# An audio tower on eight cores: frames loaded once and turned by TensorE, Wqkv in a buffer of its own

## The chip, the cores and the metric

The kernel runs on the eight cores of one Trainium2 chip. Each core takes 16 of the 128 sequences; the weights go to every core, and the cores exchange nothing. The metric is the time of one execution on the device in microseconds (us), that of the slowest core. The profile is of one execution, on its slowest core. Engines are PE (TensorE, matmuls), DVE (VectorE), ACT (ScalarE), POOL (GpSimd) and SP, whose queue issues the loads and stores.

## The reference, cut to what matters

```python
# x: (128, 375, 64) float32; 16 frames of 64 features make a token: 23 tokens of 1024 a sequence
x = x[:, :23 * 16].reshape(128, 23, 1024)
h = layer_norm(layer_norm(x, g1, b1) @ W + b, g2, b2)      # W: 1024 x 512
n = layernorm(h)
Q, K, V = rope(n @ Wq + bq), rope(n @ Wk + bk), n @ Wv + bv # 16 heads of 32 in 4 groups
h = h + softmax(mask(Q K^T * 32 ** -0.5)) V @ Wo + bo
soft = sigmoid(pweight) - sigmoid(nweight)                 # 512 x 512 x 4 each
weight = einsum('oin,n->oi', soft, exps * sigmoid(mask_weight)) * scale
h = h + layernorm(h) @ weight.T + ffn_bias                 # ffn_bias: a quantised sum of bias bits
```

## The kernel before, in words

A core has 368 tokens (`TOK`), cut into three tiles of tokens, `TILES`: number 0 is the short one (tokens 256 to 367, 112 of them), 1 is tokens 128 to 255, 2 is tokens 0 to 127. The 1024 features are eight blocks of 128, k = 0 to 7. All large products are made of three float32r matmuls each: every operand is split into a high part (rounded by ACT: `x_high`, `w_high`, `h_high`, `wqkv_high`) and a low part (the difference, by DVE, `x_low` and so on; `w_low` of k = 1, 3, 5 is POOL's).

**First product.** `x_product(j, k)` adds tokens of tile j times block k of W into the bank `acc[j]`. It needs x with the features on the partitions. The kernel before gets the frames from memory twice: turned by the host (`x_turned_in`, 1472 KB, read by `x_high` and `x_low` from `x_stage`), and by rows (`x_rows_in`, 1472 KB, into `row_stage`), on which DVE makes each token's mean and variance (`statistics("x", j)`, `aggregate`). The first layer norm is folded in behind the product: `fold_columns` (DVE) and `fold_roots` (POOL) make three columns a token, `fold_turn` (PE) turns them, `fold_out` and `sums_out` (ACT) bring them and the sums out of PSUM, and `y_fold(j)` (PE, 19 rows deep) adds the correction to tile j. `add_fold` adds the parts for tile 0.

**From y to the projections.** DVE and POOL do two norms for each tile: `statistics("y", j)`, `aggregate`, `add_eps`, POOL's `inverse_root`, `y_centre(j)` with the rows of `rows_all`, `y_scale(j)`, and the same statistics for h. ACT normalises, PE turns the tile (`h_turn`), ACT and DVE split it (`h_high`, `h_low`). `project(n)`, n = 0 (keys), 1 to 4 (queries), 5 (values), wants all three tiles and its piece of Wqkv split (`wqkv_low(0)` to `(2)`, two blocks each); ACT brings block n out (`evacuate(n)`), and DVE and POOL turn it by its angles (`rope_swap`, `rope_sine`, `rope_cosine`, `rope_keys` at L987, `rope_queries`). Scores of four sequences at a time, softmax, values, the product with Wo, the last norm and the feed-forward follow; the change leaves them as they are.

**The feed-forward's weights** are computed on the side: pweight and nweight, 8192 KB, come in eight units of 1024 KB (two loads each, `load_unit(u)` at L251), ACT takes tanh of each half in place (`unit_tanhs(u, a)`), and PE sums the bits (`unit_product(u)`) into `unit_bank`. The units go round three slots: `unit_stage`, `x_stage` and `row_stage`. Unit 1 waits for the last x_low, unit 2 for the statistics of x, later ones for the unit_product that frees their slot. Wqkv is loaded over W's buffer `w_stage` once W is split; Wo over it again once Wqkv is split.

**Order.** The list of each engine is written out by hand, and an engine takes its list in order: an instruction that waits for a semaphore holds up all behind it. All loads go through SP's one queue in the order of the calls. ACT's list has `unit_tanhs(3, 0)` and `(3, 1)` just ahead of `evacuate(0)`. DVE's list has the x_low, w_low and the statistics of x mixed as the diff shows, and `statistics("y", 2)` ahead of `y_centre(1)`.

## Time and profile before

| | before |
|---|---|
| median of the runs shown | 113.8 us (2 runs: 111.84 and 115.76) |
| the profiled execution | 112.01 us |
| its span, slowest core | 110.2 us (cores 106.1 to 110.2) |
| busy: PE, PE weight loads, DVE, ACT, POOL | 87.2, 61.9, 70.0, 52.6, 38.2 us |
| read from memory, written | 16.98 MB, 0.75 MB |

Busy time is that of the whole span. Matmuls are pipelined and their ends are modelled, so PE's busy time does not say that it runs at its peak, and from one matmul to the next the difference of the starts is the time to go by. The span is counted from the first instruction to the last.

### The profile page before, as it was taken

How to read it: one execution, taken by the hardware profiler on the slowest of the kernel's cores; microseconds unless marked ns; L12 is line 12 of the kernel's file. 1: busy time of each engine (PE TensorE's matmuls, PEld its weight loads, DVE VectorE, ACT ScalarE, POOL GpSimd, SP SyncE). 2: the span in 40 equal slices, each digit the busy share in tenths (PEclk: the TensorE clock that was granted, in tenths of full speed). 3: DMA queues.
4: the chain of work that ended last, by engine and by line, in shares of the span. 5: the costliest groups of instructions: out<-in, count | busy, mean ns of one | idle time of the engine just before them, and what ended most of it. 6: DMA issues, size and time to landing. Idle time of an engine off the chain costs nothing.

```text
span 110.2 us, 1663 instructions; the slowest of 8 cores (106.1 to 110.2 us)
## 1 busy us (share of the span) xinstructions
PE 87.2 (79%) x564; PEld 61.9 (56%) x564; DVE 70.0 (64%) x153; ACT 52.6 (48%) x81; POOL 38.2 (35%) x53
## 2 busy tenths in 40 slices
PE   6928999989997085299999808976469999939990
PEld 3324777755442042239889508845464768737890
DVE  0045627988918986596489998766984071784341
ACT  4048633343070996983385492299495021253200
POOL 7904044050010353910342430643656004209500
PEclk9995589999999955555999995999955899999999
DMA  2969999999999999967999348000000000000222
GB/s 71 175 206 246 323 224 358 339 274 251 240 295 284 264 264 255 347 230 178 204 301 330 139 95 287 7 0 0 0 0 0 6 0 0 0 3 0 83 95 95
DMA packets 14474, 17.84 MB, mean 162 GB/s; under 512 B 1185, under 2 KB 12193, under 8 KB 14466
## 3 DMA queue, kind: packets, MB, share of 16 engines
q1 hardware_dynamic: 14466, 17.74, 56.1%
q8 instruction: 4, 0.07, 0.2%
q14 instruction: 4, 0.03, 0.1%
HBM read 16.98 MB, written 0.75 MB: 161 GB/s over the span
## 4 chain that ended last, share of the span: by engine, by line
PE 35%; DVE 18%; SPq 15%; DMA 14%; issue 8%; ACT 5%; POOL 3%; DVEq 0%; POOLq 0%; ACTq 0%
DMA rows_all<-in_rows 14%; SPq L251 6%; PE acc L323 6%; PE acc L325 5%; PE acc L324 4%; PE unit_bank L480 4%; PE o_bank L426 4%; SPq L231 3%; PE s_bank L414 3%; ACT v_diag L627 2%; DVE k_diag L987 2%; SPq L230 2%; DVE h L940 2%; PE s_bank L323 2%; PE s_bank L325 2%
## 5 line engine op out<-in xcount | busy, mean ns | idle before, releaser
L323 PE MATMUL acc<-weights,acts 128*128 128x512 f32 (+3 forms) x40 | 17.4, 435 | 2.6 <-DVE weights L922 2.0
L324 PE MATMUL acc<-weights,acts 128*128 128x512 f32 (+3 forms) x40 | 16.7, 418 | 0.0
L325 PE MATMUL acc<-weights,acts 128*128 128x512 f32 (+3 forms) x40 | 16.7, 416 | 0.0
L323 PEld LDWEIGHTS acc<-weights,acts 128*128 128x128 f32 (+2 forms) x40 | 8.2, 206 | 8.7 <-DVE acts L929 4.1
L929 DVE SCALAR_TENSOR_TENSOR acts<-x_stage,columns,acts 128x368 fp32r<-128x368 f32 x8 | 5.1, 673 | 8.1 <-ACT acts L571 8.1
L769 POOL TENSOR_TENSOR qkv<-qkv,tables 128x368 f32<-128x368 f32 x5 | 5.3, 1057 | 12.8 <-DVE swapped L972 12.8
L325 PEld LDWEIGHTS acc<-weights,acts 128*128 128x128 f32 (+2 forms) x40 | 8.2, 205 | 2.0
L324 PEld LDWEIGHTS acc<-weights,acts 128*128 128x128 f32 (+2 forms) x40 | 8.2, 205 | 1.7
L323 PE MATMUL acc<-hT_hi,wqkv_hi 128*128 128x368 f32 x24 | 8.9, 372 | 0.1
L373 PE MATMUL turn_bank<-ident,norm 128*128 128x128 f32 (+1 forms) x12 | 3.2, 419 | 6.9 <-issue 3.6
L426 PE MATMUL o_bank<-v_diag,probT 128*128 128x128 f32 x32 | 5.4, 321 | 4.0 <-DVE probT L1022 2.3
L324 PE MATMUL acc<-hT_lo,wqkv_hi 128*128 128x368 f32 x24 | 8.4, 352 | 0.0
L325 PE MATMUL acc<-hT_hi,wqkv_lo 128*128 128x368 f32 x24 | 8.4, 351 | 0.0
L594 ACT ACTIVATE unit_stage<-unit_stage 128x1024 f32<-128x1024 f32 x6 | 6.2, 1050 | 3.5 <-DMA unit_stage<-in_ffn_units 3.4
L426 PEld LDWEIGHTS o_bank<-v_diag,probT 128*128 128x128 f32 x32 | 4.8, 225 | 5.0 <-DVE probT L1022 4.9
L594 ACT ACTIVATE x_stage<-x_stage 128x1024 f32<-128x1024 f32 x6 | 6.0, 1045 | 3.3 <-DMA x_stage<-in_ffn_units 3.3
L922 DVE TENSOR_TENSOR weights<-w_stage,weights 128x512 fp32r<-128x512 f32 (+1 forms) x7 | 5.8, 836 | 2.7 <-ACT weights L575 2.7
L575 ACT ACTIVATE weights<-w_stage 128x512 fp32r<-128x512 f32 x8 | 4.8, 622 | 5.4 <-DMA w_stage<-in_W 5.4
L414 PE MATMUL s_bank<-k_diag,qkv 128*32 128x92 f32 x128 | 4.4, 302 | 3.5 <-DVE qkv L992 3.5
L763 POOL TENSOR_TENSOR weights<-w_stage,weights 128x512 fp32r<-128x512 f32 x3 | 3.9, 1301 | 9.1 <-ACT weights L575 9.1
L373 PEld LDWEIGHTS turn_bank<-ident,norm 128*128 128x128 f32 (+1 forms) x12 | 2.1, 218 | 8.6 <-issue 8.6
L785 POOL TENSOR_TENSOR acts<-oT,acts 128x368 fp32r<-128x368 f32 x4 | 3.6, 901 | 9.4 <-ACT acts L643 9.4
(137 smaller groups left out, 200.8 us busy)
## 6 DMA issues: line engine op xcount, KB each, us to landing
unit_stage<-in_ffn_units SPq DMA_DIRECT2D x6, 512.0 KB, 9.3
x_stage<-in_ffn_units SPq DMA_DIRECT2D x6, 512.0 KB, 7.2
row_stage<-in_ffn_units SPq DMA_DIRECT2D x4, 512.0 KB, 8.2
w_stage<-in_W SPq DMA_DIRECT2D x3, 512.0 KB, 10.7
w_stage<-in_Wqkv SPq DMA_DIRECT2D x3, 512.0 KB, 9.7
x_stage<-in_x_turned SPq DMA_DIRECT2D x3, 368.0 KB, 8.2
row_stage<-in_x_rows SPq DMA_DIRECT2D x2, 512.0 KB, 11.9
w_stage<-in_Wo SPq DMA_DIRECT2D x1, 1024.0 KB, 8.5
```

The lines of the kernel that those rows point to most:

```text
L251: sp.dma_start(unit_bits[u % UNIT_SLOTS][:, a], rows[a]).then_inc(unit_here[u], 16)
L323: nc.tensor.matmul(bank, lh, rh, start=first, stop=False)
L324: nc.tensor.matmul(bank, lh, rl, start=False, stop=False)
L325: return nc.tensor.matmul(bank, ll, rh, start=False, stop=last)
L373: mm = nc.tensor.transpose(turn_bank[:, k * P:k * P + m], norm1[0:m, j % 2, k * P:(k + 1) * P], ident[0:m, 0:m])
L414: mm = nc.tensor.matmul(heads[quadrant(s), :, e, 0:SEQ], qkv[:, 1 + e, tok:tok + Q], k_diag[:, :, tok:tok + SEQ], start=True, stop=True)
L426: mm = nc.tensor.matmul(o_bank[:, g * P:(g + 1) * P], probT[:, c % 2, g * PER:(g + 1) * PER, :].rearrange("p a q -> p (a q)"), v_diag[:, c ...
L575: nc.scalar.activation(w_hi[:, k, :], w_raw[:, k, :], ACT.Copy).then_inc(w_hi_s, 1)
L594: nc.scalar.activation(t, t, ACT.Tanh, scale=0.5).then_inc(unit_tanh, 1)
L769: nc.gpsimd.tensor_tensor(v, v, table(cos, OWN), ALU.mult).then_inc(rope_cos, 1)
L922: return nc.vector.tensor_tensor(dst, src, hi.bitcast(F32), ALU.subtract)
L929: nc.vector.scalar_tensor_tensor(out=x_lo[:, k, 0:TOK], in0=x_raw[:, k, :], scalar=extra[:, k, 0:1], in1=x_hi[:, k, 0:TOK].bitcast(F32), o ...
```

## The change

Frames are loaded once, by rows, in three column groups (`X_GROUPS`: blocks 0 and 1, 2 and 3, 4 to 7), the two long tiles together (`load_long`) and the short one (`load_short`). `x_turn(k)` has PE transpose block k of the three tiles into one of four banks, and `x_high` and `x_low` read it there; a bank is used again once the x_low that read it is done. Wqkv has its own buffer, `wqkv_stage`, and is loaded without a wait. The units go round four slots: `unit_stage`, `row_stage`, the upper half of `w_stage`, and `wqkv_stage`. The first units' waits, the order of all loads and of the work of PE, ACT and DVE change. In the diff cut below, lines that only rename are left out.

```diff
-UNIT_SLOTS = 3
+UNIT_SLOTS = 4
-X_GROUPS = [(0, 1), (1, 1), (2, 2), (4, 2), (6, 2)]
+W_GROUPS = [(0, 1), (1, 1), (2, 2), (4, 2), (6, 2)]
+X_GROUPS = [(0, 2), (2, 2), (4, 4)]
...
-        slots = [unit_stage, x_stage, row_stage]
+        slots = [unit_stage, row_stage, w_stage[:, KH * HID:], wqkv_stage]
...
-        f_diag = x_stage[:, 2 * UNIT:2 * UNIT + KH * P].rearrange("p (k q) -> p k q", q=P)
+        f_diag = row_stage[:, 2 * UNIT:2 * UNIT + KH * P].rearrange("p (k q) -> p k q", q=P)
...
+        x_bank = [turn_bank, s_bank[1], unit_bank, o_bank]
...
+            def load_long(i):
+                cols = slice(X_GROUPS[i][0] * P, sum(X_GROUPS[i]) * P)
+                sp.dma_start(x_rows[:, 0:2, cols], x_rows_in[0:2 * P, cols].rearrange("(j p) d -> p j d", p=P)).then_inc(x_long_here[i], 16)
+
+            def load_short(i):
+                cols = slice(X_GROUPS[i][0] * P, sum(X_GROUPS[i]) * P)
+                sp.dma_start(x_tile(0)[:, cols], x_rows_in[2 * P:TOK, cols]).then_inc(x_short_here[i], 16)
 
             def load_wqkv(i):
-
-                w_split(sp, 2 * i + 1)
                 sp.dma_start(wqkv_raw[i], Wqkv[:, i * PIECE:(i + 1) * PIECE].rearrange("(k p) n -> p k n", p=P)).then_inc(wqkv_here[i], 16)
 
             def load_unit(u):
                 if u == 1:
-                    sp.wait_ge(x_lo_s, KX)
+                    sp.wait_ge(x_turned, KX)
+                    sp.wait_ge(moments["x"], NT)
                 elif u == 2:
-                    sp.wait_ge(moments["x"], NT)
+                    w_split(sp, KX - 1)
+                elif u == 3:
+                    sp.wait_ge(wqkv_lo_s, WQKV_PIECES)
                 elif u >= UNIT_SLOTS:
                     sp.wait_ge(unit_acc, u - UNIT_SLOTS + 1)
...
             def load_wo():
-                sp.wait_ge(wqkv_lo_s, WQKV_PIECES)
+                w_split(sp, KX - 1)
...
-            load_frames(0)
+            load_long(0)
             load_columns()
-            load_frames(1)
-            load_frames(2)
+            load_w(0)
+            load_short(0)
+            load_w(1)
+            load_long(1)
+            load_short(1)
+            load_w(2)
             load_gates()
-            load_frames(3)
-            load_rows(0)
-            load_rows(1)
-            load_rows(2)
-            load_frames(4)
+            load_long(2)
+            load_short(2)
+            load_w(3)
+            load_w(4)
+            load_b()
+            load_wqkv(0)
+            load_wqkv(1)
             load_qkv_bias()
             load_tables()
-            load_b()
+            load_row_vectors()
             load_unit(0)
-            load_row_vectors()
+            load_wqkv(2)
             load_unit(1)
             load_unit(2)
-            load_wqkv(1)
-            load_wqkv(0)
-            load_wqkv(2)
+            load_wo()
             load_unit(3)
             load_unit(4)
             load_unit(5)
-            load_wo()
...
+            def x_turn(k):
+                pe.wait_ge(ident_set, 1)
+                pe.wait_ge(x_long_here[group_of(X_GROUPS, k)], 16)
+                pe.wait_ge(x_short_here[group_of(X_GROUPS, k)], 16)
+                if k >= len(x_bank):
+                    pe.wait_ge(x_lo_s, k - len(x_bank) + 1)
+                for j in range(NT):
+                    t, m = TILES[j]
+                    mm = nc.tensor.transpose(x_bank[k % len(x_bank)][:, t:t + m], x_tile(j)[:, k * P:(k + 1) * P], ident[0:m, 0:m])
+                mm.then_inc(x_turned, 1)
...
             warm_up()
+            x_turn(0)
+            x_turn(1)
             x_product(1, 0)
             x_product(2, 0)
+            x_product(0, 0)
+            x_turn(2)
             x_product(1, 1)
-            x_product(0, 0)
             x_product(2, 1)
             x_product(0, 1)
+            x_turn(3)
             x_product(1, 2)
             x_product(2, 2)
             x_product(0, 2)
+            x_turn(4)
             x_product(1, 3)
             x_product(2, 3)
-            x_product(2, 4)
             x_product(0, 3)
-            x_product(2, 5)
+            x_turn(5)
+            x_product(0, 4)
+            x_turn(6)
+            x_product(0, 5)
+            x_turn(7)
             x_product(1, 4)
-            x_product(0, 4)
-            x_product(0, 5)
+            x_product(0, 6)
+            fold_turn()
+            x_product(0, 7)
             x_product(1, 5)
-            fold_turn()
-            x_product(0, 6)
-            x_product(0, 7)
             x_product(1, 6)
             y_fold(0)
+            x_product(1, 7)
+            x_product(2, 4)
+            x_product(2, 5)
+            y_fold(1)
             x_product(2, 6)
-            x_product(1, 7)
-            y_fold(1)
             x_product(2, 7)
-            spread_f_bias()
+            unit_product(0)
             y_fold(2)
-            unit_product(0)
             h_turn(0)
...
             project(1)
+            spread_f_bias()
             unit_product(3)
...
             x_high(7)
-            w_high(6)
             w_high(7)
+            wqkv_high(0)
             fold_out()
+            wqkv_high(1)
             sums_out()
             unit_tanhs(0, 0)
             unit_tanhs(0, 1)
+            wqkv_high(2)
             unit_tanhs(1, 0)
+            h_normalise(0)
             unit_tanhs(1, 1)
-            h_normalise(0)
-            unit_tanhs(2, 0)
             h_high(0)
-            unit_tanhs(2, 1)
             h_normalise(1)
-            wqkv_high(0)
             wf_high(0)
             h_high(1)
             h_normalise(2)
-            wqkv_high(1)
+            unit_tanhs(2, 0)
             h_high(2)
+            unit_tanhs(2, 1)
             unit_tanhs(3, 0)
-            wqkv_high(2)
             unit_tanhs(3, 1)
             evacuate(0)
...
             x_low(2)
+            w_low(2)
             x_low(3)
             gates_of_bits()
-            w_low(2)
             x_low(4)
             w_low(4)
             statistics("x", 0)
             x_low(5)
             statistics("x", 1)
             aggregate("x", 0)
+            x_low(6)
             statistics("x", 2)
+            w_low(6)
             aggregate("x", 1)
             aggregate("x", 2)
             fold_columns()
-            x_low(6)
             x_low(7)
-            w_low(6)
             w_low(7)
             gates_on_rows()
-            ffn_bias()
+            wqkv_low(0)
             add_fold()
...
             wf_low(0)
-            wqkv_low(0)
+            wqkv_low(1)
             h_low(2)
-            wqkv_low(1)
             wqkv_low(2)
+            ffn_bias()
             rope_swap(0)
```

## Rows read from the trace of the kernel before

**Rows 1.** Spans of the cores: the slowest one.

```profile
core 4: 110.2 us, clock 0.861
```

**Rows 2.** Chain of waits of core 4: start us, us, what.

```profile
18.04 15.30 DMA rows_all<-in_rows
...
85.52 0.43 PE acc L324
...
87.33 0.23 PE acc L324
...
101.61 0.43 PE turn_bank L448 x4
```

**Rows 3.** Windows: length; busy PE, PE loads, DVE, ACT, POOL; granted clock; DMA share; GB/s.

```profile
7.50:14.70 7.20, 6.62 (x15) 4.70 (x16) 3.93 (x8) 4.07 (x8) 1.94 (x2) 0.53 1.00 287
...
23.50:36.20 12.70, 11.07 (x50) 5.29 (x48) 9.04 (x28) 4.19 (x7) 1.23 (x2) 1.00 0.94 270
```

**Rows 4.** Timeline of DVE.

```profile
13.02 0.69 DVE L922 TENSOR_TENSOR weights<-w_stage,weights 128x512 fp32r<-128x512 f32 x1
...
17.65 1.28 DVE L886 BATCH_NORM_STATS2 stats<-row_stage 112x6 f32<-112x512 f32 x2 [0.56 <-DMA row_stage<-in_x_rows]
18.85 0.59 DVE L929 SCALAR_TENSOR_TENSOR acts<-x_stage,columns,acts 128x368 fp32r<-128x368 f32 x1
...
22.39 1.11 DVE L929 SCALAR_TENSOR_TENSOR acts<-x_stage,columns,acts 128x368 fp32r<-128x368 f32 x2
...
36.24 0.67 DVE L886 BATCH_NORM_STATS2 stats<-acc 128x6 f32<-128x512 f32 x1
...
48.98 2.34 DVE L922 TENSOR_TENSOR wqkv_lo<-w_stage,wqkv_hi 128x1024 fp32r<-128x1024 f32 x2
...
55.90 2.83 DVE L987 TENSOR_TENSOR k_diag<-qkv,swapped 32x368 f32<-32x368 f32 x4
```

**Rows 5.** Timeline of PE: start us, us, engine, line, operation, out<-in.

```profile
7.53 0.51 PE L323 MATMUL acc<-weights,acts 128*128 128x512 f32 x1 [2.02 <-DVE weights L922]
...
24.34 0.82 PE L350 MATMUL turn_bank<-ident,fold 128*32 128x128 f32 x6 [0.45 <-POOL fold L751]
...
33.14 1.12 PE L361 MATMUL acc<-norm 19*128 19x512 f32 x2
34.19 1.07 PE L480 MATMUL unit_bank<-unit_stage,gate_sums 128*32 128x256 f32 x16
```

**Rows 6.** Timeline of ACT.

```profile
5.55 0.59 ACT L571 ACTIVATE acts<-x_stage,columns 128x368 fp32r<-128x368 f32 x1
...
43.23 1.06 ACT L588 ACTIVATE wqkv_hi<-w_stage 128x1024 fp32r<-128x1024 f32 x1 [0.86 <-DMA w_stage<-in_Wqkv]
...
52.82 0.57 ACT L619 ACTIVATE qkv<-acc,qkv_bias 128x368 f32<-128x368 f32 x1 [2.14 <-PE acc L325]
```

**Rows 7.** DMA issues in three windows: count, KB each, median us to landing.

```profile
x_stage<-in_x_turned SPq DMA_DIRECT2D x1, 184.0 KB, 3.9
...
w_stage<-in_W SPq DMA_DIRECT2D x1, 512.0 KB, 14.1
...
x_stage<-in_ffn_units SPq DMA_DIRECT2D x2, 512.0 KB, 5.2
```

**Rows 8.** Timeline of SP's queue: the second frames' piece and unit 7.

```profile
2.12 0.43 SPq L230 DMA_DIRECT2D x_stage<-in_x_turned  x1
...
63.05 0.92 SPq L251 DMA_DIRECT2D x_stage<-in_ffn_units  x2
```

**Rows 9.** Timeline of POOL.

```profile
22.63 1.56 POOL L751 TENSOR_TENSOR fold<-moment_x,half 128x6 f32<-128x6 f32 x1 [4.37 <-DVE moment_x L904]
...
54.15 1.27 POOL L769 TENSOR_TENSOR qkv<-qkv,tables 128x368 f32<-128x368 f32 x1 [6.78 <-DVE swapped L972]
```

**Rows 10.** Windows, as rows 3: half a microsecond before the scores.

```profile
66.00:66.50 0.50, 0.03 (x4) 0.03 (x5) 0.50 (x2) 0.50 (x1) 0.00 (x0) 0.50 1.06 375
```

**Rows 11.** Costliest groups, page of the profile: op x count, busy, mean ns.

```profile
L594 ACT ACTIVATE unit_stage<-unit_stage 128x1024 f32<-128x1024 f32 x6 | 6.2, 1050 | 3.5 <-DMA unit_stage<-in_ffn_units 3.4
```

More of the change, by code:

```diff
@@ L188, in audio_tower, with group_of, x_tile @@
         unit_tanh, unit_acc, gate_sums_s, wf_lo_s, gates_zero = sem("unit_tanh"), sem("unit_acc"), sem("gate_sums_s"), sem("wf_lo_s"), sem("gates_zero")
-        def group_of(k):
-            return next(i for i, (at, n) in enumerate(X_GROUPS) if at <= k < at + n)
+        def group_of(groups, k):
+            return next(i for i, (at, n) in enumerate(groups) if at <= k < at + n)
+        def x_tile(j):
+            return x_rows[0:TILES[j][1], TILES[j][0] // P, :]
         def w_split(engine, k):
@@ L671, in _ @@
             w_high(0)
+            x_high(1)
             w_high(1)
-            x_high(1)
             x_high(2)
+            w_high(2)
             x_high(3)
-            w_high(2)
+            w_high(3)
             gate_tanhs()
             x_high(4)
-            w_high(3)
             w_high(4)
@@ L878, in statistics @@
                 if key == "x":
-                    dve.wait_ge(rows_x_here[j], 16)
+                    for here in x_short_here if j == 0 else x_long_here:
+                        dve.wait_ge(here, 16)
                 elif key == "y" and j == 0:
```

42 lines of the change are left out of this document (20 added, 22 removed).

## The prediction

> **What bounds the kernel now.** I read the spans of the cores first: core 4 is the slowest [rows 1]. Its profiled execution took 112.0 us, 1.8 around the span. The median shown, 113.8, is that of two runs (111.8 and 115.8), so the sum below is made against 112.0, near the lower of them. Next the chain of waits: the first third ends in the load of `rows_all`, 15.3 us from the queue to the landing at 33.3 [rows 2]. The windows then show that PE was no less in use: first at half clock, later at full clock, 11.1 us busy of 12.7 up to 36.2, with the DMA engines at 0.94 [rows 3]. So frames, weights, PE and DVE all end near each other. The timelines give the hinge, which I call T: the statistics of the last token tile of y start at 36.24 on DVE [rows 4], just behind `y_fold(2)`, which PE began at 33.14 [rows 5], and some DVE work on the other tiles. Everything later hangs on T: 15.1 us after it the third split of Wqkv ends (51.32) [rows 4], the first `evacuate(0)` starts at 52.82 [rows 6], the keys at 55.90 [rows 4], and the end follows with DVE, POOL and PE handing over to each other.
>
> **Start.** The change takes out the 1472 KB of turned frames but wants row frames ahead of the first product. Up to the last part of W the queue carries 3551 KB where it carried 5023, and that part took 14.1 us to land [rows 7]; at 270 to 287 GB/s [rows 3] W and frames are complete 5.2 to 5.6 us earlier, and DMA stops being the bound up to there. The first turn needs 648 KB (256 and 112 of frames, 256 of W and 24 of columns ahead of them). As much had gone out with the second 184 KB piece of now, issued at 2.12 [rows 8] and landed 3.9 later: 6.0 [rows 7]. Three transposes follow. A transpose of a 128-block is 0.11 us at full clock (four in 0.43) [rows 2]; at half clock I take 0.23, so 0.7 for three. The split of a block starts at 6.8, and the first product 1.98 us after that, as now (5.55 to 7.53) [rows 5, 6]: 8.8, or 1.3 later. Edges: 1.0 (clock up) to 2.0.
>
> **PE up to the fifth turn.** A matmul of 512 columns starts the next one 0.43 later at half and 0.23 later at full clock [rows 2], so a product of three is 1.28 or 0.69. The eight turns add 24 transposes, 8 x 0.33 = 2.6 us at full clock. With the clock up at 14.7 as now [rows 3]: three products of k=0 to 12.6, turn 2 to 13.3, one product to 14.6, two to 16.0, turn 3 to 16.3, three products to 18.4, turn 4 to 18.7.
>
> **The step that I think decides: DVE behind PE.** Every x_low now reads a bank that PE must first have filled, and DVE takes its list in order. `statistics("x", 0)`, which began at 17.65 when its rows had landed [rows 4], stands behind x_low(4) and w_low(4), and these behind turn 4. From 18.7: a handover and x_high 0.7 (as 0.59) [rows 6]; three x_low at 0.55 (two took 1.11), two w_low at 0.6 (0.69 with overlap), three tiles of statistics at 1.20 (17.65 to 18.85), small ones 0.65 [rows 4]: 7.1 us together, so the fold columns are ready at 26.5 where they were at 22.4 [rows 4]. The order also puts x_low(6) and w_low(6) in between, 1.2 of it. POOL's root takes 0.3 and 1.56 more [rows 9]: 28.4. `fold_turn`, at 24.34 now [rows 5], cannot start before 28.5. Meanwhile PE has done its products up to (0,6), which waits for w_low(6) at 26.05; from 24.2 to 28.5 it works 0.7. After 29.3 it still has eight products: (0,7), (1,5), (1,6), (1,7), (2,4), (2,5), (2,6), (2,7) = 8 x 0.69 = 5.6; three y_fold at 1.05 = 3.15 (1.12 each with overlap), and unit_product(0), 1.07, which is now ahead of y_fold(2) [rows 5]. With 0.3 for handovers T is 39.4: **+3.2**. The DVE work on tiles 0 and 1 of y is then done early, but the list has centre(1) behind the statistics of tile 2, so little of it is won.
>
> **Clock.** Idle from 24.2 to 28.5 is the sort of gap that cost the level: it was half at 66.0 [rows 10], where PE had nothing to do until the queries were ready, and half for most of the stretch to 14.7, behind the pause after the warm-ups [rows 3]. The ends are 0, the level holds, and 2.4, twelve matmuls at half (12 x 0.2), about what the first products pay now. I take half, **+1.2**, as PE still does one product and one turn in the gap. The Trainium skill (TensorE: Matmul & The Clock Gate, Part 4: PE-mode transpose) says that transposes do not count as PE work the way matmuls do and don't bring the full clock. By that rule the eight turns hold nothing up, and the term would be the 2.4 end.
>
> **From T to the keys: unit 3.** Its slot is now `wqkv_stage`, so SP issues it only when DVE has split all of Wqkv; ACT has both of its tanhs ahead of `evacuate(0)`. First the gain: the first Wqkv split has moved ahead, so one of 1.15 (two in 2.34) [rows 4] is gone from the run behind T, and wqkv_high(0), 1.06 [rows 6], no longer stands before h_high(1): the last split ends 13.0 after T, not 15.1. Then the price. Units 1, 2 and Wo have long landed, the queue is empty. A unit issued on an empty queue landed 5.2 us after each of its two issues, the second 0.45 behind the first [rows 7, 8]: 5.65. Two tanhs at 1.05 [rows 11]: 2.1. `evacuate(0)` starts 20.8 after T, where it was 16.6: +4.2. The keys follow 2.6 later (ACT 0.57 [rows 6], shuffle about as long, cosine 1.27 [rows 9]), against 3.1 now, where evacuate(1) came late: **+3.7**. Ends: 3.0, and 4.5 with a late completion. The Trainium skill (DMA: Bandwidth & Descriptors, Anatomy of one DMA — SWDGE (gpsimd) path) fits about 2.0 us plus the bytes at 436 GB/s, though for the GpSimd path: an estimate of 4.4 us for 1 MB. By that the term would be 2.5.
>
> **What I cost at nothing.** `ffn_bias` (seven small DVE operations and one of 512 columns, some 2 us) moves into DVE's wait for evacuate(0), and `spread_f_bias` (512 columns, 1 us) into PE's wait for unit 3; were that wait gone, each would cost 1 at most. Statistics in other pieces, the other home of f_diag, the wait on x_low of later PE steps: their releasers are long done. Wo comes early; nobody waited for it. Units 4 to 7 queue behind unit 3, 4 us each (1024 KB at 270 GB/s [rows 3]), and land by about 35 after T; their tanhs come later than that or beside waits. PE's pause before the scores grows by 2 us; 0 to 1, I take 0.
>
> Sum: 112.0 + 3.2 + 1.2 + 3.7 = **120.1 us**.
>
> **Rivals.**
> A, PE is not held up by DVE. For it: DVE has waits in the first 17 us and PE is the fuller engine up to 36 [rows 3]. Against: the list is in order, the 7.1 us are its own work. Then T is 18.7 + 2.1 (k=3) + 1.0 (turns 5 to 7) + 2.8 (four products) + 0.8 + 9.8 + 0.3 = 35.5, or -0.7, and the time 115.0.
> B, not slower: as A, and unit 3 is no wait, since project(0) and (1) with their halved clock end as late as its tanhs. Its place is ACT's line before evacuate(0). It decides if the load and tanhs take less than about 3 us behind the last split; the end is then 112.0 - 0.7 - 0.5 = 110.8, and under 109.8 if `rows_all`, no longer awaited [rows 2], lets DVE start T another 1.0 earlier. Against: 5.65 of load and 2.1 of tanhs are more than twice that.
> C, the clock: the gap before fold_turn costs the full 2.4 and the longer pause before the scores 1.0: 122.3. For it: the half level in [rows 3, 10], each behind a pause. The rule on transposes of the Trainium skill (TensorE: Matmul & The Clock Gate, Part 4) points the same way.
> D, the queue: the frames' pieces land no earlier, since rows in pieces of 1 KB move slower. Then turn 4 waits, +1: 121.
>
> **Chances.** The forecast 0.50, C 0.20, A 0.12, D 0.06, B 0.12 (of it 0.05 below 109.8). From A some lands within two per cent of 112.0, so same 0.10, faster 0.06, slower 0.84 (two per cent is about what such a measurement can tell from no change). The range leaves out B and the tails: low 115.0 (A) to 123.5 (C, with unit 3 at its upper end).
>
> **What would show it.** Right: fold_turn near 28.5 with an idle of over 1 us before it, released by POOL; T near 39 to 41; ACT idle over 3 us before the tanhs of unit 3, released by its load; DMA at zero for some 8 us before that; keys 23 us behind T. Wrong: fold_turn at 25 (A), evacuate(0) released by PE (B), or a first product before 8 or after 10.

## The result and the profile after

The changed kernel takes 126.5 us (median of 11 runs, 124.4 to 130.5); the kernel before, run beside it, 112.9 (10 runs, 111.8 to 115.8). The ratio is 1.117 (95% interval 1.108 to 1.126). The forecast was slower, at 120.1 and at most 123.5: the sign is right, the time 6.4 us over the forecast and 3.0 over the upper end. The profiled execution took 126.8, its slowest core 125.0 of it. In this execution, and in the profiled ones of e3, e4, c3 and f1 below, the chip was in a slower state with a lower granted clock on some cores, so they are read core by core, and the ratios with an interval are of undisturbed executions alone.

The spans of the cores first. Before, they lay between 106.1 and 110.2 us; after:

```profile
core 1: 125.0 us, clock 0.836
core 2: 122.4 us, clock 0.861
core 3: 118.1 us, clock 0.884
...
core 5: 124.3 us, clock 0.835
core 6: 118.4 us, clock 0.885
```

They now lie 7 us apart. Core 3 with 1.8 around its span would be 119.9, next to the forecast; cores 1 and 5 lie 6 us above it. (All times of a core count from its own first instruction. Where two cores are set side by side below, it is taken that they began together, which the trace doesn't show.) So there are two questions: why every core is slower, and why some are so much slower than others.

The chain of waits of core 1 (start, length, what), where [rows 2] had the load of `rows_all`:

```profile
2.20 5.39 DMA row_stage<-in_x_rows
...
10.29 0.77 PE acc L334
...
26.63 1.64 issue
...
29.19 1.11 issue
30.30 1.46 PE turn_bank L373 x6
...
53.88 1.34 DVE wqkv_lo L956
...
58.60 7.36 DMA wqkv_stage<-in_ffn_units
65.98 1.06 ACT wqkv_stage L627
```

Three places: the short frames' first piece, landed at 7.59; the gap ahead of `fold_turn`; and 7.4 us of unit 3. The windows of core 1, columns as in [rows 3]:

```profile
10.30:16.00 5.70, 5.70 (x15) 4.51 (x16) 0.66 (x2) 0.92 (x3) 1.28 (x1) 0.50 1.04 304
16.00:28.20 12.20, 10.02 (x49) 7.34 (x48) 9.84 (x19) 6.75 (x13) 2.56 (x2) 1.00 0.94 263
...
31.70:37.20 5.50, 5.50 (x13) 3.20 (x12) 0.71 (x1) 5.36 (x7) 0.00 (x0) 0.56 0.93 241
37.20:44.20 7.00, 7.00 (x36) 3.63 (x35) 4.74 (x11) 0.56 (x1) 1.46 (x2) 1.00 0.66 204
44.20:60.00 15.80, 9.89 (x54) 5.92 (x54) 13.60 (x31) 7.39 (x10) 6.25 (x7) 0.58 0.00 0
```

PE is busy all of 10.3 to 16.0 at the 1.2 GHz level (0.50), and again all of 31.7 to 37.2 at 0.56, mostly that level, behind the gap. DMA moves nothing from 44.2 to 60.0, as the prediction asked to see. On core 3 the stretch behind `fold_turn` kept 2.4 GHz, with PE just as full:

```profile
28.20:39.60 11.40, 11.14 (x52) 6.08 (x52) 6.77 (x18) 6.04 (x7) 1.46 (x2) 1.00 0.95 281
```

The first loads of core 1, from 2 to 6 us, before and then after; the last number is the GB/s moved:

```profile
2.00:6.00 4.00, 3.54 (x6) 1.20 (x4) 0.00 (x0) 0.66 (x4) 3.30 (x3) 1.00 0.77 180
...
2.00:6.00 4.00, 4.00 (x6) 1.35 (x4) 0.00 (x0) 0.24 (x2) 3.29 (x3) 1.00 0.88 141
```

PE's timeline of core 1 (start, length, engine, line, operation, and in brackets the idle time before it with its releaser), for [rows 5]:

```profile
4.57 1.63 PE L366 MATMUL turn_bank<-ones 128*128 128x512 f32 x2
7.72 0.51 PE L346 MATMUL turn_bank<-ident,row_stage 112*128 112x112 f32 x3 [1.53 <-DMA row_stage<-in_x_rows]
10.29 0.77 PE L334 MATMUL acc<-weights,acts 128*128 128x512 f32 x1 [1.74 <-DVE weights L956]
...
30.30 1.46 PE L373 MATMUL turn_bank<-ident,fold 128*32 128x128 f32 x6 [1.11 <-issue]
...
42.09 1.07 PE L504 MATMUL unit_bank<-unit_stage,gate_sums 128*32 128x256 f32 x16
43.10 1.12 PE L384 MATMUL acc<-norm 19*128 19x512 f32 x2
```

DVE's of core 1, for [rows 4]; the line at 44.25 is T:

```profile
22.22 1.28 DVE L920 BATCH_NORM_STATS2 stats<-row_stage 112x6 f32<-112x512 f32 x2
...
28.39 0.17 DVE L936 TENSOR_SCALAR fold<-moment_x 128x3 f32<-128x3 f32 x1
...
44.25 0.70 DVE L920 BATCH_NORM_STATS2 stats<-acc 128x6 f32<-128x512 f32 x1 [1.36 <-PE acc L384]
...
53.80 2.63 DVE L956 TENSOR_TENSOR wqkv_lo<-wqkv_stage,wqkv_hi 128x1024 fp32r<-128x1024 f32 x1
...
56.95 1.21 DVE L956 TENSOR_TENSOR wqkv_lo<-wqkv_stage,wqkv_hi 128x1024 fp32r<-128x1024 f32 x1
...
70.55 1.17 DVE L1021 TENSOR_TENSOR k_diag<-qkv,swapped 32x368 f32<-32x368 f32 x1 [0.37 <-issue]
```

And POOL's of core 1, for [rows 9]: the root behind the fold columns, which ends at 30.19, 0.11 ahead of `fold_turn` (the profile puts the 1.11 of idle time there down to "issue"); and the work beside which the split at 53.80 took 2.63 in place of 1.21.

```profile
28.85 1.34 POOL L784 TENSOR_TENSOR fold<-moment_x,half 128x6 f32<-128x6 f32 x1 [5.39 <-DVE moment_x L938]
...
51.63 3.72 POOL L824 TENSOR_TENSOR h<-h,rows_all 112x512 f32<-112x512 f32 x3
```

**Unit 3 and the neighbours.** ACT's timeline of core 1, of core 2 and of core 3:

```profile
65.98 2.00 ACT L627 ACTIVATE wqkv_stage<-wqkv_stage 128x1024 f32<-128x1024 f32 x2 [9.88 <-DMA wqkv_stage<-in_ffn_units]
67.89 1.01 ACT L652 ACTIVATE qkv<-acc,qkv_bias 128x368 f32<-128x368 f32 x2
...
62.16 2.00 ACT L627 ACTIVATE wqkv_stage<-wqkv_stage 128x1024 f32<-128x1024 f32 x2 [10.10 <-DMA wqkv_stage<-in_ffn_units]
...
59.15 2.00 ACT L627 ACTIVATE wqkv_stage<-wqkv_stage 128x1024 f32<-128x1024 f32 x2 [7.65 <-DMA wqkv_stage<-in_ffn_units]
61.06 1.01 ACT L652 ACTIVATE qkv<-acc,qkv_bias 128x368 f32<-128x368 f32 x2
```

and SP's queue on the same three, which gives the issue of unit 3 (`x2`: its two loads) and of unit 4 behind it:

```profile
58.19 0.92 SPq L259 DMA_DIRECT2D wqkv_stage<-in_ffn_units  x2
59.15 2.38 SPq L259 DMA_DIRECT2D unit_stage<-in_ffn_units  x2
...
54.16 0.92 SPq L259 DMA_DIRECT2D wqkv_stage<-in_ffn_units  x2
...
53.58 0.92 SPq L259 DMA_DIRECT2D wqkv_stage<-in_ffn_units  x2
```

From issue to tanh: 7.79, 8.00, 5.57 us. Over all eight cores, from the same kind of rows: "product" is the start of the first product, "fold" the start of `fold_turn`, T as in the prediction, "issued" and "load" the issue of unit 3 and the time from it to its first tanh, "keys" the start of `rope_keys`:

```
core          0      1    |  2      3    |  4      5    |  6      7
product     11.58  10.29  |  9.87   9.33 | 10.07   9.87 |  9.49  11.44
fold        30.65  30.30  | 28.80  28.25 | 29.02  29.72 | 28.45  30.51
T           42.06  44.25  | 40.22  39.65 | 40.42  43.60 | 39.85  41.90
T - fold    11.4   13.9   | 11.4   11.4  | 11.4   13.9  | 11.4   11.4
issued      56.00  58.19  | 54.16  53.58 | 54.36  57.54 | 53.79  55.84
load         5.47   7.79  |  8.00   5.57 |  5.38   8.24 |  5.49   8.19
keys - T    24.0   26.3   | 26.5   24.1  | 23.9   26.8  | 24.0   26.7
```

In each of the pairs (0,1), (2,3), (4,5), (6,7) the core that issues unit 3 first has it in 5.4 to 5.6 us, the other waits 7.8 to 8.2. The last split of Wqkv ends 13.9 behind T on all of them.

### The profile page after: what moved, and what is told of

Its sections match the earlier page's. It is cut to its first block, busy times and chain, and to the rows that moved or that the text cites. A ratio compares the mean times of both kernels' runs of the same rounds, so it can differ in the third digit from the quotient of the medians.

```text
span 125.0 us, 1726 instructions; the slowest of 8 cores (118.1 to 125.0 us)
## 1 busy us (share of the span) xinstructions
PE 95.6 (76%) x588; PEld 66.7 (53%) x588; DVE 71.4 (57%) x153; ACT 52.2 (42%) x81; POOL 38.1 (30%) x53
## 4 chain that ended last, share of the span: by engine, by line
PE 56%; DVE 12%; DMA 10%; ACT 8%; issue 7%; POOL 3%; SPq 1%; DVEq 0%; ACTq 0%; POOLq 0%
PE acc L334 12%; PE acc L335 10%; PE acc L336 10%; DMA wqkv_stage<-in_ffn_units 6%; PE unit_bank L504 5%; DMA row_stage<-in_x_rows 4%; PE o_bank L449 3%; PE s_bank L437 3%; ACT v_diag L660 2%; DVE wqkv_lo L956 2%; PE acc L384 2%; DVE hT_lo L956 2%; PE s_bank L336 1%; PE s_bank L335 1%; PE s_bank L334 1%
## 5 line engine op out<-in xcount | busy, mean ns | idle before, releaser
L334 PE MATMUL acc<-weights,acts 128*128 128x512 f32 (+3 forms) x40 | 18.6, 465 | 4.0 <-DVE weights L956 1.7
L335 PE MATMUL acc<-weights,acts 128*128 128x512 f32 (+3 forms) x40 | 17.2, 430 | 0.0
L336 PE MATMUL acc<-weights,acts 128*128 128x512 f32 (+3 forms) x40 | 17.1, 428 | 0.0
L334 PEld LDWEIGHTS acc<-weights,acts 128*128 128x128 f32 (+2 forms) x40 | 8.6, 216 | 9.8 <-issue 5.8
L336 PEld LDWEIGHTS acc<-weights,acts 128*128 128x128 f32 (+2 forms) x40 | 8.5, 212 | 2.2
L334 PE MATMUL acc<-hT_hi,wqkv_hi 128*128 128x368 f32 x24 | 9.4, 393 | 0.0
L335 PEld LDWEIGHTS acc<-weights,acts 128*128 128x128 f32 (+2 forms) x40 | 8.6, 215 | 1.4
L627 ACT ACTIVATE wqkv_stage<-wqkv_stage 128x1024 f32<-128x1024 f32 x4 | 4.0, 1044 | 9.9 <-DMA wqkv_stage<-in_ffn_units 9.9
L437 PEld LDWEIGHTS s_bank<-k_diag,qkv 128*32 128x32 f32 x128 | 3.7, 140 | 5.3 <-DVE qkv L1026 5.0
L963 DVE SCALAR_TENSOR_TENSOR acts<-turn_bank,columns,acts 128x368 fp32r<-128x368 f32 x2 | 1.2, 600 | 9.0 <-ACT acts L604 8.9
L595 ACT ACTIVATE norm<-h,moment_h 128x512 f32<-128x512 f32 (+1 forms) x3 | 2.4, 810 | 9.4 <-DVE moment_h L953 9.4
L334 PEld LDWEIGHTS acc<-hT_hi,wqkv_hi 128*128 128x128 f32 x24 | 5.3, 221 | 1.9 <-issue 1.9
```

The lines of the kernel that those rows point to most:

```text
L334: nc.tensor.matmul(bank, lh, rh, start=first, stop=False)
L335: nc.tensor.matmul(bank, lh, rl, start=False, stop=False)
L336: return nc.tensor.matmul(bank, ll, rh, start=False, stop=last)
L437: mm = nc.tensor.matmul(heads[quadrant(s), :, e, 0:SEQ], qkv[:, 1 + e, tok:tok + Q], k_diag[:, :, tok:tok + SEQ], start=True, stop=True)
L627: nc.scalar.activation(t, t, ACT.Tanh, scale=0.5).then_inc(unit_tanh, 1)
```

## The experiments

Thirteen kernels. The stage times in the table are medians over the eight cores of one profiled execution, in us; "evac(0)" is the start of `evacuate(0)`, "scores" that of the first scores on PE. The last column is the ratio of time to the kernel before:

```
                        product fold    T   T-fold  evac(0)-T   keys-T  scores-keys  ratio [95%]
before                    7.6   24.2  34.3  10.0   16.5          19.6     10.6
after                    10.0   29.4  41.2  11.4   22.5 (24.1)   25.2     10.6   1.117 [1.108, 1.126]
e1 three slots           10.0   29.3  40.7  11.4   17.0 (17.0)   20.3     11.1   1.079 [1.065, 1.093]
e2 statistics early      10.1   27.8  39.2  11.4   22.6 (25.2)   25.3     10.6   1.104 [1.093, 1.115]
e3 unit 3 alone          10.2   29.1  40.5  11.4   21.2 (22.6)   23.9     10.9   1.119 [1.109, 1.129]
e4 fill the gap           9.6   29.0  40.4  11.4   23.0 (24.5)   25.7     10.7   1.114 [1.105, 1.123]
e5 start clock           10.0   27.4  39.8  12.6   22.8 (24.9)   25.5     10.6   1.109 [1.097, 1.120]
e6 short frames first     9.0   26.4  37.8  11.4   23.0 (24.7)   25.7     10.6   1.097 [1.082, 1.112]
e7 = e1 + e2              9.7   27.2  38.6  11.4   16.7 (17.0)   19.8     11.1   1.045 [1.034, 1.057]
b1 before, unit 3 late    7.3   23.8  34.0  10.0   23.6 (25.8)   26.2     10.6   1.069 [1.056, 1.083]
c1 = e7 + e6              8.7   24.4  35.8  11.4   17.0 (17.0)   20.1     11.1   1.022 [1.007, 1.037]
c2 = c1 + bias back       8.7   24.2  34.8  10.6   16.8 (16.9)   19.9     10.6   1.012 [1.001, 1.024]
c3 = c2 + tile by tile    8.9   24.6  38.3  13.7   14.0 (14.0)   17.2     10.6   1.011 [0.999, 1.023]
d1 = e7 + turns twice    10.5   28.2  39.6  11.4   16.6 (17.0)   19.7     11.1   1.063 [1.047, 1.079]
f1 last units small      10.2   29.5  40.9  11.4   21.6 (22.7)   24.2     10.6   median 124.0 against 112.7
```

(In brackets the core that waits longest. T of c3 is not comparable: DVE does other work ahead of it. f1 has no interval; 124.0 over 112.7 is 1.101.)

### e1, three slots

```diff
-UNIT_SLOTS = 4
+UNIT_SLOTS = 3
-        slots = [unit_stage, row_stage, w_stage[:, KH * HID:], wqkv_stage]
+        slots = [unit_stage, row_stage, w_stage[:, KH * HID:]]
-                elif u == 3:
-                    sp.wait_ge(wqkv_lo_s, WQKV_PIECES)
```

> The changed kernel with the units going round three slots only (unit_stage, row_stage, upper w_stage); unit 3 waits for unit_product(0) and no longer for the last split of Wqkv. Theory (unit 3's late load holds ACT ahead of evacuate(0)): its load is issued some 14 us earlier, right behind unit_product(0), ACT's wait of 9.9 us for it goes, the keys come about 20 us after T (start of the last statistics of y) instead of 26.3, and the kernel is 5.5 to 6.5 us faster than the changed one, ratio to before 1.06 to 1.07. Rival (the load only fills a time in which the projections at half clock would be awaited): at most 1 us, ratio 1.11.

121.3 us, 1.079: by the two ratios some 4 us of the 13.7 come from the slot, less than the 5.5 to 6.5 expected. `evacuate(0)` stands 17.0 behind T on seven cores (16.7 on core 0), and PE releases it, as ACT's timeline of core 1 shows, where unit 3 did before:

```profile
51.12 2.00 ACT L625 ACTIVATE unit_stage<-unit_stage 128x1024 f32<-128x1024 f32 x2
56.37 0.57 ACT L650 ACTIVATE qkv<-acc,qkv_bias 128x368 f32<-128x368 f32 x1 [3.25 <-PE acc L334]
```

So unit 3 costs 21.3 - 17.0 = 4.3 us on the early core of a pair and up to 7.1 on the late one (24.1 - 17.0); 0.5 comes back ahead of the scores (11.1 for 10.6), where `spread_f_bias` now has no wait to hide in.

### e2, the statistics of x early

```diff
             w_low(2)
+            statistics("x", 0)
             x_low(3)
             gates_of_bits()
+            statistics("x", 1)
             x_low(4)
             w_low(4)
-            statistics("x", 0)
-            x_low(5)
-            statistics("x", 1)
             aggregate("x", 0)
-            x_low(6)
             statistics("x", 2)
-            w_low(6)
+            x_low(5)
...
             fold_columns()
+            x_low(6)
+            w_low(6)
```

> The changed kernel with DVE's list alone changed: statistics of x of tile 0 before x_low(3), of tile 1 before x_low(4), of tile 2 before x_low(5), fold_columns before x_low(6). Theory (the three statistics stand behind x_low(4), and PE waits for DVE in the second half of the first product): fold_turn 2.5 to 3.5 us earlier, T 2.5 to 5 earlier (the larger where the clock is kept), ratio 1.08 to 1.10. Rival (PE's own extra work and the late start make T, the DVE order is hidden): T moves by less than 0.7, ratio 1.11 to 1.12.

123.8 us, 1.104. `fold_turn` comes 1.6 earlier and T 1.9, more than the rival had (under 0.7) and less than the theory (2.5 at least). The longest idle of PE from 16 to 31 us on core 3 is now 0.79, so DVE no longer holds it up, and still T is at 39. The rest of the shift before T is not DVE's. The cores tell what it is: on core 0, the only one with the full clock from 9 to 14 us, T comes 26.9 behind the first product, on the others 28.5 to 29.7. And with the shorter pauses ahead of `fold_turn` (0.79 and 0.48) T - fold is 11.4 on all eight: no core lost the level there.

### e3, unit 3 alone on the queue

```diff
+                if u == 4:
+                    sp.wait_ge(unit_here[3], 16 * 2)
```

> The changed kernel with one wait more on SP: unit 4 is issued only when unit 3 has landed. Theory (unit 3 took 7.4 to 7.8 us and not the 5.65 of the prediction because units 4 to 7 are issued right behind it and share the DMA engines): its load takes 5.5 to 6, evacuate(0) comes 1.5 to 2 earlier; but unit 4 lands later, so evacuate(2) may wait: kernel 0 to 2 faster, ratio 1.10 to 1.12. Rival (a load after a long empty queue is slow by itself): the load stays at 7.4 to 7.8 and the kernel is 1 to 3 slower.

126.8 us, 1.119. The load is 5.2 to 5.4 on five cores and 5.8 on one, 6.7 on cores 0 and 7. Core 2, where it was 8.00, SP's queue and ACT:

```profile
54.34 0.92 SPq L261 DMA_DIRECT2D wqkv_stage<-in_ffn_units  x2
59.56 0.92 SPq L261 DMA_DIRECT2D unit_stage<-in_ffn_units  x2
...
59.52 2.00 ACT L629 ACTIVATE wqkv_stage<-wqkv_stage 128x1024 f32<-128x1024 f32 x2 [7.28 <-DMA wqkv_stage<-in_ffn_units]
61.43 1.01 ACT L654 ACTIVATE qkv<-acc,qkv_bias 128x368 f32<-128x368 f32 x2
```

Nothing is won in the end: units 4 to 7 come later, and on some cores the scores stand up to 14 us behind the keys. So a core's own later units cost an early core only 0.2 us. The neighbour shows too. In this run a core's queue holds nothing beside unit 3, and the two slow loads are those beside which the neighbour was loading: core 0 issued 0.4 us behind core 1, core 7 issued at 59.95, when core 6 had been issuing units 4 to 7 since 56.89.

```profile
59.95 0.92 SPq L261 DMA_DIRECT2D wqkv_stage<-in_ffn_units  x2
...
66.66 2.00 ACT L629 ACTIVATE wqkv_stage<-wqkv_stage 128x1024 f32<-128x1024 f32 x2 [8.80 <-DMA wqkv_stage<-in_ffn_units]
```

### e4, the gap ahead of fold_turn filled; e5, the start filled

```diff
# e4
             x_product(1, 4)
+            fill(2)
             x_product(0, 6)
+            fill(1)
             fold_turn()
# e5
-WARM_UPS = 3
+WARM_UPS = 4
             x_turn(1)
+            fill(2)
             x_product(1, 0)
```

`fill(n)` is n float32 products of 512 columns into a bank that holds nothing yet.

> The changed kernel with three idle matmuls of 512 float32 columns (ones into s_bank0, which nobody uses then) where PE waits: two ahead of x_product(0,6), one ahead of fold_turn; no result changes. Theory (the pause ahead of fold_turn costs the full clock on the slowest cores: matmuls at 0.43 for 5 to 6 us behind it on cores 1 and 5, where T is 44.0 against 40 on the cores that keep it): granted clock 1.0 from 25 to 40 on all cores, T 2 to 4 us earlier on the slowest ones, ratio 1.08 to 1.10. Rival (clock falls by other work): no change or 1 us slower.

125.0 us, 1.114, where 1.08 to 1.10 was expected: the interval overlaps that of the changed kernel, so in time nothing is shown. The clock was kept all the same: T stands 11.4 behind `fold_turn` on all eight cores, and the median T moves by 0.7. The stretch on core 1, which had 0.56:

```profile
30.60:36.00 5.40, 5.12 (x21) 3.28 (x22) 2.92 (x9) 4.44 (x6) 0.00 (x0) 1.00 0.97 274
```

> The changed kernel with idle matmuls at the start: four warm-ups for three, and two more (512 float32 columns, ones into s_bank0) between x_turn(1) and the first product, where PE waits 1.7 us; no result changes. Theory (the first product now starts 2.5 us later on all cores, behind a pause that only turns break, and so every core runs its first products at 1.2 GHz, where most cores of the kernel before kept 2.4): first products at 0.23 a matmul on most cores, fold_turn 1.5 to 2.5 us earlier, ratio 1.09 to 1.105. Rival (the clock falls at the start whatever PE does, or ACT and DVE set the pace there): fold_turn moves by less than 0.7 and the ratio stays at 1.11 to 1.12.

123.7 us, 1.109. The window behind the first product on core 1, which had 15 matmuls in 5.7 us:

```profile
9.80:16.00 6.20, 6.19 (x30) 5.00 (x31) 2.09 (x4) 2.22 (x6) 1.29 (x1) 1.00 0.98 313
```

The first product is at 10.0 as in the changed kernel, `fold_turn` 2.0 earlier, but T only 1.3: on five cores T - fold is now 12.5 to 12.7. PE waits there no longer than in the changed kernel (0.34, 1.63 and 1.11 us on every core of both), so why five cores lost the level for a while, and not two, stays open. One gap's gain was partly paid at the next.

### e6, short frames first

```diff
+            load_short(0)
             load_long(0)
...
             load_w(0)
-            load_short(0)
```

> The changed kernel with the first short piece of frames issued first and the long piece second, ahead of the columns and W. Theory (the first turn waits for the piece that is fourth in SP's queue and takes 5.4 us to land, and the 648 KB ahead of it are what makes it late): the first turn starts at 6.0 to 6.5 in place of 6.8 to 7.7, but W lands later, at 7.5 to 8; first product 0.5 to 1.0 earlier, kernel 0.5 to 1 faster, ratio 1.105 to 1.115. Rival (the engines are slow in the first microseconds whatever the order): first product and time as in the changed kernel.

122.9 us, 1.097. PE on core 1:

```profile
6.28 0.71 PE L346 MATMUL turn_bank<-ident,row_stage 112*128 112x112 f32 x3
...
9.05 0.47 PE L334 MATMUL acc<-weights,acts 128*128 128x512 f32 x1 [1.74 <-DVE weights L956]
```

The first turn comes at 6.3 for 7.7, with no pause behind the warm-ups, and from 9 to 14 us seven of the cores have the full clock (core 5 0.71). T is 3.3 us earlier, 1.0 of it the first product's start. Landing and clock together make this the largest single part ahead of T.

### e7, slots and statistics; c1, short frames too; c2, the bias back; c3, tile by tile

e7 is e1 with e2, c1 adds e6, c2 adds:

```diff
-            unit_product(0)
             y_fold(2)
+            unit_product(0)
+            spread_f_bias()
...
-            spread_f_bias()
...
             wqkv_low(0)
+            ffn_bias()
             add_fold()
...
-            ffn_bias()
```

c3 gives DVE and POOL the norms of y and h one tile after the other. It was expected faster than the kernel before, at 0.975 to 0.99.

> The changed kernel with both edits: units in three slots, and the statistics of x earlier in DVE's list. Theory (two separate losses, each in series): the gains add, 3.7 and 1.3 per cent, ratio 1.06 to 1.07; T at 38.5 to 40, keys 20.3 behind it. Rival (they overlap: with unit 3 early, what T gains is lost to a wait for units 1 to 3 or for Wqkv's splits): ratio 1.075 to 1.085.

> The changed kernel with three edits together: three slots, statistics of x early, short frames first. Theory (the losses are in series, and the start keeps its clock when its pause is short): T at 36 to 38 on most cores, keys 20 behind it, ratio 1.02 to 1.035. Rival (with DVE's order mended, PE waits for nothing at the start any more and the earlier start gives no more than 0.5): ratio 1.04.

> As c1_three_parts_undone, and ffn_bias back ahead of add_fold, spread_f_bias and unit_product(0) behind y_fold(2). Theory (with unit 3 early, ffn_bias and spread_f_bias have lost the wait that covered them: scores came 11.1 behind the keys and not 10.6, keys 20.3 behind T and not 19.6; and unit_product(0) stands 1.07 ahead of T): 1.5 to 2.5 us faster than c1, ratio 1.00 to 1.015. Rival (they are hidden as DVE and PE wait there anyway): 1.0 faster, by unit_product(0) alone.

> As c2_bias_back, and the two norms behind the first product done tile by tile on DVE and POOL: all of tile 0 and 1 ahead of the statistics of tile 2 of y. Theory (the changed order of products ends tile 0 and 1 early, and DVE's list gives that away by putting centre(1) and what follows behind the last tile): T stays within 0.5 and the last h_low comes 9 to 10 us behind it and not 12: 2 to 3 us faster than c2, ratio 0.975 to 0.99, faster than the kernel before. Rival (the turns and splits of three tiles through the one turn bank set this stretch): less than 1 us faster than c2.

116.4, 114.1, 113.0 and 113.3 us. In c1 T is at 35.8; in c2 it is 1.1 earlier, 0.9 of it behind `fold_turn`, where `unit_product(0)` with its 1.07 stood ahead of `y_fold(2)`, and the scores are back at 10.6. The time fell by 1.2 us, near the rival's 1.0 and under the theory's 1.5. What is left of the change in c2 (frames by rows, the turns on PE, `wqkv_stage` without a slot) is 1.012, its interval beginning at 1.001. Against the kernel before, c2's first product is 1.1 later, T 0.5 and the keys another 0.3, out of some 1.4 us of time. c3 gains nothing over it. No version beat the kernel before.

e2 alone is worth 1.3 points of ratio, e2 on top of e1 3.4, so the two gains do more than add, where the expectation had them add at best. A part of the reason shows in e2's cores: their loads of unit 3 are 5.3 on cores 0, 5 and 6, 6.3 on core 3 and 7.3 to 9.3 on the others. Part of what such a core wins before T it gives back at the load; without the slot nothing takes it back. That this accounts for all of the 2.1 points was not tried.

### b1, the kernel before with unit 3 late

```diff
+                if u == 3:
+                    sp.wait_ge(wqkv_lo_s, WQKV_PIECES)
...
-            unit_tanhs(3, 0)
             wqkv_high(2)
+            unit_tanhs(3, 0)
```

> The kernel before with that one part of the change alone: unit 3 is issued only when DVE has split the third piece of Wqkv (and ACT has wqkv_high(2) ahead of unit 3's tanhs, so that it can). Theory (unit 3's load and tanhs in series ahead of evacuate(0)): issue at 50 to 51.5 on the slowest core, 5.7 to 7.8 us of load, 2.1 of tanhs, evacuate(0) at 59 to 61 in place of 50 to 53; the keys 6.5 to 8 later, less what evacuate(1) was late; ratio 1.055 to 1.075. Rival (the later units of the kernel before would wait in its place anyway): ratio under 1.02.

119.8 us, 1.069: one wait, with nothing else changed but the order of one rounding, makes over half of the loss (6.9 points of 11.7; taken out of the changed kernel, in e1, the slot gave 3.8). And the pairs are back; ACT on core 1, then on core 2:

```profile
54.20 2.00 ACT L596 ACTIVATE unit_stage<-unit_stage 128x1024 f32<-128x1024 f32 x2 [8.00 <-DMA unit_stage<-in_ffn_units]
...
58.64 2.00 ACT L596 ACTIVATE unit_stage<-unit_stage 128x1024 f32<-128x1024 f32 x2 [11.20 <-DMA unit_stage<-in_ffn_units]
```

Cores 1, 3, 5, 6 start `evacuate(0)` at 56.1 to 56.6, their neighbours 0, 2, 4, 7 at 59.6 to 61.2.

### d1, every turn done twice

```diff
                     mm = nc.tensor.transpose(x_bank[...][:, t:t + m], x_tile(j)[...], ident[0:m, 0:m])
+                for j in range(NT):
+                    ... the same transposes again ...
                 mm.then_inc(x_turned, 1)
```

> As e7_slots_and_statistics (three slots, statistics of x early), but each x_turn done twice into the same bank, so 24 transposes more. Theory (once DVE's statistics are out of the way PE's own work ends the first product, so the eight turns cost their 2.6 us at full clock, and as much again when doubled): T 2 to 3.5 later, ratio 1.065 to 1.08 against 1.045. Rival (the turns lie in PE's waits for DVE and ACT): T within 1 of e7, ratio 1.045 to 1.055.

119.3 us, 1.063 where e7 has 1.045: 24 more transposes make 1.8 points, 2.0 us, with intervals that overlap. T moves by 1.0, as the rival said, but the clock at the start differs: from 9 to 14 us four cores had all of it here (0, 2, 5, 6), two in e7 (4, 7). Taken from cores with the full clock, T stands 28.2 behind the first product here and 26.9 on core 4 of e7 (and on core 0 of e2), and the first product 0.3 later behind the first turn: 1.6 together. So the turns' own work is about 1.6 of PE's path at full clock, of the 2.6 in the prediction's working.

### f1, units 4 to 7 at a sixteenth of their size

```diff
+                part = UNIT_OUT // 16 if u >= UNIT_SLOTS else UNIT_OUT
                 for a in range(2):
-                    sp.dma_start(unit_bits[u % UNIT_SLOTS][:, a], rows[a])...
+                    sp.dma_start(unit_bits[u % UNIT_SLOTS][:, a, :, 0:part], rows[a][:, :, 0:part])...
```

> The changed kernel, with the loads of units 4 to 7 cut to a sixteenth of their columns (so the FFN sums of these units are made from what the slots held before; all instructions stay). In the changed kernel the time from the issue of unit 3 to its first tanh is 5.4 to 5.6 us on one core of each of the pairs (0,1), (2,3), (4,5), (6,7) and 7.8 to 8.2 on the other, always the one that issues it later. Theory P: the later core's unit 3 shares the memory with its neighbour's units 4 to 7; then it is 5.2 to 5.6 on all eight cores here, evacuate(0) stands 21.0 to 21.4 behind T everywhere, and the slowest core is 2 to 3 us shorter (ratio 1.09 to 1.10). Rival Q: the core's own units 4 to 7 do it; holding them back (e3) took only 0.2 to 0.4 us off and left 6.7 on two cores, and this run would leave those too. Rival R: the later cores are slow for another reason (a longer issue, both halves in one queue): then 7 to 8 stays on one core of each pair and the ratio stays near 1.11.

124.0 us beside 112.7. (The kernel leaves out most of four units, so its output is not the layer's.) Load of unit 3 by core: 5.93, 5.56 | 6.80, 5.42 | 6.09, 5.66 | 5.79, 5.61. The late core of a pair (0, 2, 4, 6 here) lies 0.2 to 1.4 over its neighbour, where it lay 2.3 to 2.9 over. Core 0 issued its unit 3 3.4 us behind core 1 and had it in 5.9; in the changed kernel core 5, 3.2 behind core 4, needed 8.2. Rival R is out. P's "5.2 to 5.6 on all eight" is missed, and the 6.80 of core 2, issued 1.4 behind core 3's, may be the two unit 3 themselves overlapping, as on cores 0 and 1 of e3 (6.70). Between P and Q this run alone doesn't decide for the late core, since it takes away both the neighbour's units 4 to 7 and the core's own. e3 helps: with its own units held back and its neighbour's running, core 7 took 6.7, over the 5.2 to 5.4 of an undisturbed core and under the 8.2 of the changed kernel. So the neighbour's loads are shown to count, about 1.3 us on that one core; the other 1.5 came only where the core's own later units were queued as well, and how it divides was not measured. The ratio of the medians fell from 1.12 to 1.10, as P said, but the runs scatter from 122.1 to 124.6.

## Why the prediction was right or wrong

By its own steps, core 1 being the slowest: T 44.25 for 40.6 (+3.7), T to the keys 26.3 for 23.4 (+2.9), keys to scores 11.0 for 10.6 (+0.5), scores to the end 43.4 against 43.8 before (-0.4). Together 6.7, and 120.1 + 6.7 = 126.8, the time of that execution.

- **Start, first frames landed at 6.0, first product at 8.8: too early, and with it the clock.** The frames landed at 7.59 (2.20 + 5.39), the product began at 10.29; on the eight cores 9.3 to 11.6. The way from landing to product was right (2.7 for 2.8). The step that failed is "As much had gone out with the second 184 KB piece of now": equal bytes ahead of it did not mean an equal landing. The early rate was lower too: from 2 to 6 us the cores moved 136 to 169 GB/s, before 165 to 191; from 0 to 6 us their mean rates (91 to 116, before 113 to 133) make, by estimate, 546 to 696 kB moved by 6.0, on six of the eight cores less than the 648 KB (664 kB) needed; before it was 678 to 798, enough on all eight. And the half level up to 14.7, which the prediction took "as now" from core 4 [rows 3], was the worst of the eight: from 8 to 12 us cores 0, 3 and 6 had 1.00 before and core 7 0.96, and cores 1, 2 and 5, with 0.57 to 0.65 there, had 1.00 from 12 on. After the change every core has 0.50 to 0.83 from 12 to 14. e5 and e6 show that it is the longer pause behind the warm-ups: filled, the full level holds on all eight cores, shortened on seven. e6 gives 3.3 us of T for both together.
- **DVE behind PE, fold_turn at 28.5: right to the place, too much blame.** Counted from the first product the working gave 19.7 us; core 1 took 20.0, the median 19.0. POOL's root behind the columns (28.39) ends 0.11 ahead of it, as drawn. But the step was said to be the one that decides, and rival A's sum, what would be without it, was 35.5 for T. e2 takes the hold away and T is 39.2. PE was the fuller engine all along: 5.70 of 5.70 and 10.02 of 12.20 us busy up to the gap. DVE's order is worth 1.6 to 1.9 us, no more, as long as the start is late and at half clock; with that mended too, in c1, T is 35.8, which is A's number.
- **fold_turn to T, 10.9 us plus clock 1.2: the clock term mis-sized where it counted.** In the changed kernel it is 11.4 with the level kept, on six cores, and 13.9 where it fell, on cores 1 and 5. The term was 2.5 there and 0 elsewhere; the prediction took the middle of its ends, 1.2, and no core of this execution showed that. (Other runs do have values between, 12.5 to 12.7 on five cores of e5.) The slowest core of eight takes the upper end. The Trainium skill's rule (TensorE: Matmul & The Clock Gate, Part 4: PE-mode transpose), that transposes do not count as PE work, gave 2.4 there, and cores 1 and 5 agree with it: the level fell. On the other six it held, with the same instructions and the same idle times to 0.01 us (1.64 ahead of the product, 1.11 ahead of `fold_turn`), so neither the rule nor the gap alone tells which core pays. e4 shows that it takes the idle time: filled, 11.4 on all eight; e2, with shorter pauses, has the same.
- **The core it was added to.** The sum starts from core 4, whose T of 36.24 was itself late: DVE had waited 2.70 us for `rows_all` (T - fold 11.9, where six cores had 10.0), and the median T of before is 34.3. Against that median the change moved T by 6.9 us, not by the 3.2 and 1.2 of the sum. The line is from DVE's timeline of core 4, before:

```profile
33.36 0.75 DVE L940 SCALAR_TENSOR_TENSOR h<-h,moment_y,rows_all 112x512 f32<-112x512 f32 x1 [2.70 <-DMA rows_all<-in_rows]
```

- **The last split 13.0 behind T: 13.9.** One split runs beside POOL's `h<-h,rows_all` and takes 2.63 for 1.21. The row for two undisturbed ones, 2.34 [rows 4], had no POOL beside it. With this the last split is 0.9 later than in the working.
- **Unit 3's load 5.65: right for a core alone, 2.2 short for the slowest.** Early cores took 5.4 to 5.6. The step that failed is "the queue is empty": this core's was, its neighbour's was not, and the core's own later units came right behind. The pairs in the changed kernel, e2, e4 and b1 show it, and e3 and f1 with less beside the load. The tanhs and `evacuate(0)` followed 1.9 later for 2.1; keys another 2.66 for 2.6. The Trainium skill's fit (DMA: Bandwidth & Descriptors, Anatomy of one DMA — SWDGE (gpsimd) path) would have made 4.4 by the prediction's estimate; the shortest load seen here is 5.2 (e3).
- **Costed at nothing:** `ffn_bias` and `spread_f_bias` stand in the wait (58.1 to 60.3 on DVE) as said, and `spread_f_bias` costs 0.5 where the wait is gone (e1, 11.1 for 10.6). `unit_product(0)` ahead of `y_fold(2)` was counted with 1.07, and c2 gives 0.9 of it back.
- **Rivals.** A and B are out: `fold_turn` did not come at 25, and ACT's releaser ahead of `evacuate(0)` was unit 3's load. The third sign of being wrong, a first product after 10, did come, on cores 0, 1, 4 and 7. C was right in its first half (the full 2.4), and its pause before the scores cost 0.5 on core 1, 0.9 on core 2 and 0 on the others. D, that the frames land no earlier, has a true core: the first short piece landed later than the second x_turned piece had, though turn 4 was not where it told.

What the whole had wrong is the kind of core. Each term but the clock's was worked out for an undisturbed core, and three such cores (3, 4 and 6) came within 1 us of the forecast, 118.1 to 119.1 + 1.8. That is in part luck: they were spared the 1.2 for the clock, and lost about as much by the late start and the last split. The time is that of the slowest of eight, and each new wait (start, gap, load) had its own spread. The spans were 4.1 us apart before and 6.9 after.

Still open: why the early rate of the frames by rows was lower, so that the short piece needed 5.39 us; which core loses the clock at a gap; and how the late core's extra 2.3 to 2.9 us divide between the neighbour's loads and its own. Of the three causes of the loss the slot is shown in both directions (e1 and b1), the late start by e5 and e6, and DVE's order by e2 and e7; the clock at the gap is shown by e4 and e2 in T - fold, not in the time.

## What to carry to other kernels

Where every core waits on the same kind of transfer or clock step, work each term out for the worst core, not for the typical one. Take the upper end of a term such as the clock's, since one of eight cores is likely to find it: of the six kernels here with the full gap ahead of `fold_turn` (the changed one, e1, e3, e5, e6, f1), four had a core that paid nearly all of it. A load that is put behind a wait has an idle queue of its own, but the neighbour's traffic of the very same stage; a core that was 0.6 to 3.2 us late for another reason then lost 2.3 to 2.9 more. Before blaming one engine for a hold-up, ask how full the next one is in the same window: taking the hold away only gives what that one has to spare.
